# A GRU and attention recurrence on one core: other PSUM banks for z and r, other places for the seeds, no idle product

## The chip, the cores and the metric

The kernel runs on one core of a Trainium2 chip. Its time is device time in microseconds, the median of three runs. The profile is one further execution of the same program, with its own time.

## The reference

A DIEN model for 256 users with 200 history slots. A GRU runs over the embedded history (64 values a slot), attention scores compare each of its outputs with the target, and a second GRU (AUGRU), whose z gate is multiplied with the score, runs over the GRU's outputs. A small dense network follows. The two recurrences are what takes time:

```python
def step(h, inp):                       # GRU
    g, v = inp
    gh = h @ whh.T + bhh
    ...
    r = jax.nn.sigmoid(i_r + h_r)
    z = jax.nn.sigmoid(i_z + h_z)
    n = jnp.tanh(i_n + r * h_n)
    h_new = (1.0 - z) * n + z * h
    ...
def step(h, inp):                       # AUGRU, av is the attention score
    ...
    z = av * jax.nn.sigmoid(i_z + h_z)
    n = jnp.tanh(i_n + r * h_n)
    h_new = (1.0 - z) * h + z * n
```

`interests = GRU(hist)`, `att = softmax(MLP([q, k, q - k, q * k]))`, `hist = AUGRU(interests, att)`, then normalisation and three dense layers. All arithmetic is float32.

## The kernel before

The users are sorted by length and cut into four groups of 64 (`NG`, `S`). A *body* is eight time steps (`UN`), u = 0 to 7. Several recurrences run side by side: a phase says which. ALONE runs group 0's GRU on the lower 64 partitions and group 1's on the upper ones, 64 columns wide; SOFT_1 and the MIX phases are 128 columns wide, with GRUs of later groups beside AUGRUs of earlier ones; MIX_4 and SOFT_4 have two different weight sets side by side, so each product there is made in two halves of 64 columns; REST holds the last AUGRUs alone. The order of phases and their lengths come from four lengths read at run time: each engine loads them from `ends_i` with `Plan` (L284) and computes its loop bounds.

Five engines run hand-written programs that meet at semaphores. In a step TensorE (`one`, L726) makes four products: the r gate's with `keep_t` (L746) and with `v_t` (L748), and n's and z's with the state (L752, L754); `add_state` issues them at L644. The inputs' part of the gates is put into the PSUM banks ahead, for two steps at once, by *seeds* (`seed`, L629, issued at L638). A product is two instructions in the trace. r and n have two banks each, by pair of steps, z has one. The r and n seeds for the next pair are made in even steps (L774, L775), z's in odd steps, after a wait for `z_ok` (L780), which is set when ScalarE has read z out of the bank. Attention's first layer (two products, L657 and L658) lies in even steps, the second (L664), which waits for ScalarE's `att1`, in odd ones, and the third (L671) in u = 2. Fetched rows are transposed ("turned") at L611 in u = 1 and, for a second set, in u = 4. In ALONE, `keep_clock` (L681, L684) makes one more product of 256 columns in each even step, whose result nobody reads; eight more stand ahead of the first body.

ScalarE makes `r_t` (L942), `z_t` (L947), the attention's first activation in odd steps (L913) and `n_t` (L955), and files turned rows into `ring` (L859, L867). VectorE makes `m_t` (L1162), the sum in `bank_n` (L1168), in AUGRU phases `az_t` (L1175), `keep_t` (L1179), `v_t` (L1189) and the state (L1196), then the attention's share. The next step's r products need `keep_t` and `v_t`. GpSimd gathers rows of the embedding (L491): 12 gathers in an ALONE body, 16 in one of MIX_2 or MIX_3, each behind the turn that empties its place. SyncE moves the states into `ring` and the scores into `mult`.

Ahead of the loops the program sorts (products L588), zeroes `ring` on ScalarE (L839) and VectorE (L1073), turns the first rows (L691), seeds (L695), computes the target's queries (L698 to L704) and then loads the bounds (L705).

Of the kernel before, what the change touches and what calls it, by code (L numbers as in the profile page):

```python
# [11 lines left out]
ALU = mybir.AluOpType  # L12
# [14 lines left out]
NG = 4  # L27
# [15 lines left out]
class Phase:  # L43
# [11 lines left out]
    clock: bool = False  # L55
# [13 lines left out]
ALONE = Phase((GG,), False, S, 0, S, 0, first=("x1",), second=("x2",), clock=True)  # L69
ALONE_FIRST = replace(ALONE, second=("x22",))  # L70
# [13 lines left out]
def build_dien(nc, lens_row, lens_col, ints, dense, emb, gate_w, gate_b, att_w1, att_b1, att_w2, att_b2,  # L84
# [3 lines left out]
    with ctx:  # L88
# [106 lines left out]
        bank_r = [bank(f"bank_r{q}") for q in range(2)]  # L195
        bank_z = bank("bank_z")
# [4 lines left out]
        sort_bank = [bank_r[0], bank_r[1], bank_n[0], bank_n[1]]  # L201
# [274 lines left out]
        def _(pool):  # L476
# [11 lines left out]
                           allow_small_or_imprecise_dtypes=True).then_inc(s_consts, 1)  # L488

# [92 lines left out]
        def _(pe):  # L582
# [10 lines left out]
            for c in range(2):  # L593
                for k in range(2):
                    last = nc.tensor.transpose(bank_z[:, (2 * c + k) * P:(2 * c + k + 1) * P],
                                               perm[:, k, c * P:(c + 1) * P], ident[:, :])
# [32 lines left out]
            def seed(to, phase, g, x_of, first):  # L629

                for n, (mode, at, width) in enumerate(phase.parts):
# [6 lines left out]
                    mm(out_, gw[:, 6 * mode + g, :], x, start=first and n == 0, stop=True, skip_group_check=True)  # L638
# [56 lines left out]
            for to, g in ((bank_r[0], R_), (bank_z, Z_), (bank_n[0], N_)):  # L695
                seed(to, ALONE, g, lambda width: ticks(0, 0, 2, width), True)

            pe.wait_ge(s_target, 64)  # L698
            nc.tensor.transpose(bank_1[:, 0:P], target[:, :, :].rearrange("p c d -> p (c d)"),
                                ident[:, :]).then_inc(s_query, 1)  # L700
            pe.wait_ge(s_qcopy, 5)
            mm(bank_2[:, 0:4 * S], aw1[:, 0, :], query[:, :, :].rearrange("p k d -> p (k d)"), start=True,
               stop=True).then_inc(s_hq, 1)
            pe.wait_ge(s_hqs, 1)  # L704
            plan = Plan(pe)  # L705
            e = plan.e
# [19 lines left out]
            def one(phase, body, nxt=None):  # L726
# [9 lines left out]
                for u in range(UN):  # L736
# [9 lines left out]
                    add_state(bank_r[q], 0, phase, u, lambda mode: minus_r[:, mode, :], keep_t)  # L746
                    pe.wait_ge(v_ok, t1)
                    add_state(bank_r[q], 0, phase, u, lambda mode: gw[:, 6 * mode + 3 + R_, :],  # L748
# [5 lines left out]
                    add_state(bank_z, 0, phase, u, lambda mode: gw[:, 6 * mode + 3 + Z_, :], h).then_inc(z_mm, 1)  # L754
# [3 lines left out]
                    if u == 2 and phase.att_before:  # L758
                        att_layer3(phase.att_before, body + 1)
                    if u % 2 == 0:  # L760
# [6 lines left out]
                        tick, at = (u + 2, here) if u < UN - 2 else (0, then)  # L767
                        into = phase if u < UN - 2 else nxt
# [4 lines left out]
                        x_of = lambda width: ticks(at, tick, 2, width)  # L773
# [12 lines left out]
                    if u == 1 and phase.first:  # L786
# [21 lines left out]
            for k, rows_ in enumerate((P, P, D + ND)):  # L808
                pe.wait_ge(s_norm, k + 1)
                for m in range(2):  # L810
                    last = mm(bank_r[m][:, 0:B], w1_sb[0:rows_, k, m * P:(m + 1) * P], fnorm[k][0:rows_, :],
# [3 lines left out]
            for m in range(2):  # L815
                pe.wait_ge(s_h1c, m + 1)
                last = mm(bank_z[:, 0:B], w2_sb[:, m, :], h1[:, m, :], start=m == 0, stop=m == 1)
# [11 lines left out]
        def _(act):  # L829
# [13 lines left out]
            zero(0, 8).then_inc(s_zero, 1)  # L843
            zero(8, 8).then_inc(s_zero, 1)
            zero(16, 8).then_inc(s_zero, 1)
            act.wait_ge(s_permt, 1)
            for c in range(2):
                last = A(perm_t[:, c, :], bank_z[:, c * B:(c + 1) * B], ACT.Copy)
            last.then_inc(s_permc, 1)
            act.wait_ge(s_dt, 1)  # L850
            A(feat[2][D:D + ND, :], bank_2[0:ND, 0:B], ACT.Copy).then_inc(s_feat, 1)

# [20 lines left out]
            act.wait_ge(s_query, 1)  # L873
            act.wait_ge(s_setup, 1)
# [468 lines left out]
```

## Time and profile before

| | |
|---|---|
| timed runs, median (lowest to highest) | 1148.72 us (1146.28 to 1151.82) |
| the profiled execution's own time | 1141.1 us |
| its span, first to last instruction | 1139.4 us |
| TensorE busy (weight loads apart) | 959.3 us, 84% |
| VectorE, GpSimd, ScalarE busy | 756.1, 543.4, 534.9 us |
| chain that ended last | TensorE 66%, VectorE 14%, ScalarE 9%, issue 7% |
| mean granted TensorE clock | 0.969 |

Read from the updates of the state in the timeline, the stages lie so: setup to 43 us, ALONE (25 bodies) to 508, SOFT_1 to 532, MIX_2 (seven bodies) to 689, SOFT_2 to 717, MIX_3 (four) to 806, SOFT_3 to 837, MIX_4 to 866, SOFT_4 to 902, REST (11) to 1123, then the dense network.

How to read it: a row of the timeline has the start and length of an instruction (x2: both instructions of one product), its line, output and inputs, and in brackets how long its engine had been idle before it and what ended that. A row of stretches gives busy time and count of each engine, and PEclk, the granted clock as a share: 1.00 is 2.4 GHz, 0.50 is 1.2 GHz.

### The profile page before, as it was taken

To read this page: it belongs to the slowest core of one execution; us is meant where nothing else is said; L and a number is where in the kernel's file an instruction comes from. 1 tells how busy PE (TensorE), PEld (TensorE's weight loads), DVE (VectorE), ACT (ScalarE), POOL (GpSimd) and SP (SyncE) were. 2 spreads that over 40 slices of the span, in tenths; PEclk is the share of its full clock that TensorE was granted. 3 is DMA by queue.
4 is the path that set the end of the run, shared out by engine and by line. 5 is a ranking of instruction groups with operands and counts; after the bars stand their busy time and mean duration, and the time that the engine had idled before them with its cause. 6 is when DMAs were issued, how large, how long until landed. Compare 5 with 4: busy or idle time off the path is not lost.

```text
span 1139.4 us, 24751 instructions
## 1 busy us (share of the span) xinstructions
PE 959.3 (84%) x6245; PEld 834.1 (73%) x6245; DVE 756.1 (66%) x2916; ACT 534.9 (47%) x1689; POOL 543.4 (48%) x683
## 2 busy tenths in 40 slices
PE   4688888888888888888898897888798887888886
PEld 2588888888888888886777776777688755555554
DVE  7566666666666565667777777777666466666665
ACT  8255454454544454545454555455544243443442
POOL 4676676767666665736777647565550000000000
PEclk8799999999999999999999999999989699999998
DMA  4111111111111111111111111221160101001010
GB/s 123 15 30 24 24 25 24 25 24 30 25 27 24 25 24 24 25 22 30 31 26 31 29 26 28 37 42 30 30 41 20 26 19 37 18 20 35 18 37 0
DMA packets 103326, 32.84 MB, mean 29 GB/s; under 512 B 92979, under 2 KB 102644, under 8 KB 103284
## 3 DMA queue, kind: packets, MB, share of 16 engines
q1 hardware_dynamic: 86004, 23.49, 10.0%
q0 software_dynamic: 17280, 8.88, 6.3%
q8 instruction: 16, 0.26, 0.1%
q14 instruction: 26, 0.21, 0.1%
HBM read 21.10 MB, written 0.73 MB: 19 GB/s over the span
## 4 chain that ended last, share of the span: by engine, by line
PE 66%; DVE 14%; ACT 9%; issue 7%; POOL 2%; DMA 1%; DVEq 1%; POOLq 0%; SPq 0%; ACTq 0%
PE bank_r L644 18%; PE bank_z L638 7%; PE bank_n L644 7%; PE bank_z L644 6%; PE bank L684 5%; ACT z_t L947 4%; PE bank_r L638 4%; PE bank L657 4%; PE bank_n L638 4%; PE bank L658 4%; PE bank L664 4%; DVE m_t L1162 3%; ACT r_t L942 3%; DVE az_t L1175 2%; DVE keep_t L1179 2%
## 5 line engine op out<-in xcount | busy, mean ns | idle before, releaser
L491 POOL DMA_INDIRECT fetched<-emb,stage_idx x520 | 495.8, 953 | 154.2 <-issue 143.2
L942 ACT ACTIVATE r_t<-bank_r,bias_col 128x64 f32<-128x64 f32 (+1 forms) x432 | 144.4, 338 | 409.7 <-PE bank_r L644 409.5
L1162 DVE SCALAR_TENSOR_TENSOR m_t<-bank_n,bias_col,r_t 128x64 f32<-128x64 f32 (+1 forms) x432 | 134.6, 315 | 271.3 <-ACT r_t L942 249.2
L644 PE MATMUL bank_r<-keep_t,minus_r 128*128 128x64 f32 (+1 forms) x864 | 169.8, 282 | 59.3 <-DVE keep_t L1179 30.3
L644 PEld LDWEIGHTS bank_r<-keep_t,minus_r 128*128 128x128 f32 x864 | 135.3, 194 | 113.9 <-DVE keep_t L1179 80.0
L638 PE MATMUL bank_z<-ring,gw 128*128 (+1 forms) x434 | 126.6, 377 | 90.9 <-ACT z_t L947 90.9
L644 PE MATMUL bank_n<-state,gw 128*128 128x64 f32 (+1 forms) x864 | 178.0, 292 | 0.0
L947 ACT ACTIVATE z_t<-bank_z,bias_col 128x64 f32<-128x64 f32 (+1 forms) x432 | 144.4, 338 | 63.2 <-PE bank_z L644 35.2
L644 PE MATMUL bank_r<-v_t,gw 128*128 128x64 f32 (+1 forms) x864 | 170.1, 282 | 0.0
L644 PE MATMUL bank_z<-state,gw 128*128 128x64 f32 (+1 forms) x864 | 167.6, 280 | 0.0
L638 PEld LDWEIGHTS bank_z<-ring,gw 128*128 128x128 f32 x434 | 64.8, 190 | 124.9 <-ACT z_t L947 124.9
L1168 DVE SCALAR_TENSOR_TENSOR bank_n<-m_t,bias_col,bank_n 128x64 f32<-128x64 f32 (+1 forms) x432 | 136.8, 320 | 14.9
L955 ACT ACTIVATE n_t<-bank_n 128x128 f32<-128x128 f32 (+1 forms) x416 | 104.5, 251 | 82.7 <-DVE bank_n L1168 72.1
L644 PEld LDWEIGHTS bank_z<-state,gw 128*128 128x128 f32 x864 | 133.0, 196 | 0.0
L644 PEld LDWEIGHTS bank_r<-v_t,gw 128*128 128x128 f32 x864 | 132.3, 195 | 0.7 <-DVE v_t L1189 0.4
L644 PEld LDWEIGHTS bank_n<-state,gw 128*128 128x128 f32 x864 | 131.8, 194 | 1.0 <-DVE state L1196 0.2
L1196 DVE TENSOR_TENSOR state<-v_t,keep_t 128x128 f32<-128x128 f32 (+1 forms) x416 | 108.2, 260 | 14.6 <-DVE v_t L1189 0.2
L638 PE MATMUL bank_r<-ring,gw 128*128 (+1 forms) x434 | 106.9, 332 | 0.9 <-ACT ring L859 0.9
L638 PE MATMUL bank_n<-ring,gw 128*128 (+1 forms) x434 | 105.8, 329 | 0.0
L500 POOL COPY stage_idx<-table 128x4 uint32 (+1 forms) x133 | 26.9, 203 | 141.9 <-PE turn_bank L611 121.3
L684 PE MATMUL bank<-gw,ident 128*128 128x256 f32 x216 | 74.4, 435 | 8.8 <-DVE z_t L1065 8.8
L638 PEld LDWEIGHTS bank_n<-ring,gw 128*128 128x128 f32 x434 | 75.2, 197 | 5.5
(156 smaller groups left out, 1249.0 us busy)
## 6 DMA issues: line engine op xcount, KB each, us to landing
ring<-state SPq DMA_DIRECT2D x160, 64.0 KB
mult<-att_dram SPq DMA_DIRECT2D x72, 128.0 KB, 3.1
fetched<-emb,stage_idx POOLq DMA_INDIRECT x520, 2.3
gw<-gate_w SPq DMA_DIRECT2D x1, 768.0 KB, 5.5
aw<-att_w SPq DMA_DIRECT2D x2, 256.0 KB, 3.7
att_dram<-ring SPq DMA_DIRECT2D x4, 128.0 KB, 2.3
ring<-ints SPq DMA_DIRECT2D x1, 411.0 KB, 3.9
gw<-gate_w SPq DMA_DIRECT2D x2, 192.0 KB, 5.5
```

The source lines that it names most:

```text
L491: return nc.gpsimd.indirect_dma_start(out=dst, out_offset=None, in_=emb[:, :], in_offset=bass.IndirectOffsetOnAxis(ap=idx, axis=0))
L638: mm(out_, gw[:, 6 * mode + g, :], x, start=first and n == 0, stop=True, skip_group_check=True)
L644: last = mm(to[:, lo:lo + width], w_of(mode), h[:, at:at + width], start=False, stop=True, skip_group_check=True)
L657: mm(bank_1[:, 0:2 * width], aw1[:, 1, :], pair_of_states(p, width), start=True, stop=False)
L658: mm(bank_1[:, 0:2 * width], aw1[:, 3, :], qh[:, p % 2, 0:2 * width], start=False, stop=True).then_inc(s_l1, 1)
L684: mm(bank_[:, 0:2 * P], ident[:, :], gw[:, 0:2, :], start=True, stop=True, skip_group_check=True)
L942: last = A(r_t[:, at:at + width], bank_r[q][:, lo + at:lo + at + width], ACT.Sigmoid, bias=bias(mode, R_))
L947: last = A(z_t[:, at:at + width], bank_z[:, lo + at:lo + at + width], ACT.Sigmoid, bias=bias(mode, Z_))
L955: A(n_t[:, 0:w], bank_n[q][:, lo:lo + w], ACT.Tanh).then_inc(n_ok, 1)
L1162: last = v.scalar_tensor_tensor(m_t[:, at:at + width], bank_n[q][:, hn + at:hn + at + width], bias(mode, HN_), r_t[:, at:at + width], ALU. ...
L1168: last = v.scalar_tensor_tensor(to, m_t[:, at:at + width], bias(mode, N_), to, ALU.add, ALU.add)
L1196: v.tensor_tensor(after, v_t[:, 0:w], keep_t[:, 0:w], ALU.subtract).then_inc(state_ok, 1)
```

## The change

z gets two banks and r one. The z seed for the next pair is made in even steps, behind the attention's first layer, with no wait; the r and n seeds are made in odd steps, behind a wait for `r_ok`, which is set when ScalarE has read r. `keep_clock` goes, in the loops and ahead of them; 12 small products of the identity stand before the loads of the bounds. The last group's attention runs on 64 columns in SOFT_3, MIX_4 and SOFT_4. TensorE, ScalarE and VectorE load the bounds before they wait for the first rows, not after the queries. The target's queries are computed within body 0, which makes no attention product for a body before it. ScalarE zeroes `ring` in two pieces of 9 and later one of 8 units, GpSimd six units, VectorE none.

```diff
-    clock: bool = False
-ALONE = Phase((GG,), False, S, 0, S, 0, first=("x1",), second=("x2",), clock=True)
-ALONE_FIRST = replace(ALONE, second=("x22",))
+ALONE = Phase((GG,), False, S, 0, S, 0, first=("x1",), second=("x2",))
+ALONE_FIRST = replace(ALONE, att_before=0, second=("x22",))
...
-SOFT_3 = Phase((AG, AG), True, 2 * S, 2, 2 * S, 2, first=("x4",), reset=((1, 1),), soft=2)
-MIX_4 = Phase((AG, AA), True, 2 * S, 2, 2 * S, 2, first=("x4",))
-SOFT_4 = Phase((AG, AA), True, 0, 2, 2 * S, 2, reset=((1, 0),), soft=3)
+SOFT_3 = Phase((AG, AG), True, S, 2, 2 * S, 2, first=("x4",), reset=((1, 1),), soft=2)
+MIX_4 = Phase((AG, AA), True, S, 2, S, 2, first=("x4",))
+SOFT_4 = Phase((AG, AA), True, 0, 2, S, 2, reset=((1, 0),), soft=3)
...
-        bank_r = [bank(f"bank_r{q}") for q in range(2)]
-        bank_z = bank("bank_z")
+        bank_r = bank("bank_r")
+        bank_z = [bank(f"bank_z{q}") for q in range(2)]
...
+            nc.gpsimd.memset(ringf[:, 18 * RB:(RING - 8) * RB], 0.0).then_inc(s_zero, 1)
...
-            def keep_clock(bank_, n):
-
-                for _ in range(n):
-                    mm(bank_[:, 0:2 * P], ident[:, :], gw[:, 0:2, :], start=True, stop=True, skip_group_check=True)
-
+            for _ in range(12):
+                mm(bank_1[:, 0:P], ident[:, :], ident[:, :], start=True, stop=True)
+            plan = Plan(pe)
+            e = plan.e
             pe.wait_ge(s_setup, 1)
-            keep_clock(bank_1, 8)
...
                     if u % 2 == 0:
                         width = phase.att_before if u == 0 else phase.att
-                        if phase.clock:
-                            pe.wait_ge(s_a1, m)
-                            keep_clock(bank_1[:, 2 * P:4 * P], 1)
+                        if u == 2 and phase is ALONE_FIRST:
+                            pe.wait_ge(s_hqs, 1)
                         if width:
                             att_layer1(p, width, m)
...
-                        seed(bank_r[1 - q], into, R_, x_of, True)
-                        seed(bank_n[1 - q], into, N_, x_of, True)
+                        seed(bank_z[1 - q], into, Z_, x_of)
                     else:
                         width = phase.att_before if u == 1 else phase.att
-                        tick, at = (u + 1, here) if u < UN - 1 else (0, then)
-                        into = phase if u < UN - 1 else nxt
-                        pe.wait_ge(z_ok, t1)
-                        seed(bank_z, into, Z_, lambda width: ticks(at, tick, 2, width), True)
+                        pe.wait_ge(r_ok, t1)
+                        seed(bank_r, into, R_, x_of)
+                        seed(bank_n[1 - q], into, N_, x_of)
                         if width:
...
+                    if u == 0 and phase is ALONE_FIRST:
+                        target_queries()
...
-            zero(0, 8).then_inc(s_zero, 1)
-            zero(8, 8).then_inc(s_zero, 1)
-            zero(16, 8).then_inc(s_zero, 1)
+            zero(0, 9).then_inc(s_zero, 1)
+            zero(9, 9).then_inc(s_zero, 1)
...
+            act.wait_ge(s_table, NG)
+            act.wait_ge(s_misc, 1)
+            zero(RING - 8, 8)
+            plan = Plan(act)
...
-            link(v.memset(ringf[:, (RING - 8) * RB:], 0.0))
-
-            dve.wait_ge(s_hq, 1)
-            v.tensor_scalar(hq[:, :, :].rearrange("p k d -> p (k d)"), bank_2[:, 0:4 * S], ab1[:, :], None,
-                            ALU.add).then_inc(s_hqs, 1)
             plan = Plan(dve)
...
+                    if u == 1 and phase is ALONE_FIRST:
+                        query_part()
```

On TensorE, two steps of an ALONE body (u = 2 without the third layer, then u = 3). Before, behind u = 2's z product:

```order
L684 MATMUL bank_1<-gw,ident 128x256
L657 MATMUL bank_1<-state,aw1 128x128
L658 MATMUL bank_1<-qh,aw1 128x128
L638 MATMUL bank_r0<-ring,gw 128x128
L638 MATMUL bank_n0<-ring,gw 128x128
L644 MATMUL bank_r1<-keep_t,minus_r 128x64
L644 MATMUL bank_r1<-v_t,gw 128x64
L644 MATMUL bank_n1<-state,gw 128x64
L644 MATMUL bank_z<-state,gw 128x64
L638 MATMUL bank_z<-ring,gw 128x128
L664 MATMUL bank_2<-att1,aw2 128x128
```

The same place in the changed kernel:

```order
L657 MATMUL bank_1<-state,aw1 128x128
L658 MATMUL bank_1<-qh,aw1 128x128
L638 MATMUL bank_z0<-ring,gw 128x128
L644 MATMUL bank_r<-keep_t,minus_r 128x64
L644 MATMUL bank_r<-v_t,gw 128x64
L644 MATMUL bank_n1<-state,gw 128x64
L644 MATMUL bank_z1<-state,gw 128x64
L638 MATMUL bank_r<-ring,gw 128x128
L638 MATMUL bank_n0<-ring,gw 128x128
L664 MATMUL bank_2<-att1,aw2 128x128
```

Five products stood between the z product and the next keep product in the even step, and three do now; in the odd step it was two and is three.

On TensorE ahead of the first body, the end of the bounds' computation (register operations, shown as ISA) and what follows it. Before, where the queries (L699 to L702) stand ahead of it:

```order
L292 TENSOR_LOAD ends_i
L292 ISA x2
L1262 ISA x5
L1269 ISA
L1262 ISA x3
L644 MATMUL bank_r0<-keep_t,minus_r 128x64
```

In the changed kernel, where the 12 products of the identity (L682) stand ahead of it (L689 is the first turn):

```order
L291 TENSOR_LOAD ends_i
L291 ISA x2
L1264 ISA x5
L1271 ISA
L1264 ISA x3
L689 MATMUL turn_bank<-ident,fetched 128x128 x2
L638 MATMUL bank_r<-ring,gw 128x128
L638 MATMUL bank_z0<-ring,gw 128x128
L638 MATMUL bank_n0<-ring,gw 128x128
L644 MATMUL bank_r<-keep_t,minus_r 128x64
```

The bounds moved from behind the queries to ahead of the first turn, and the queries from here into body 0.

## Rows read from the trace of the kernel before

**Rows 1.** The page: a costly group (busy, mean ns, idle), and gathers' median landing.

```profile
L684 PE MATMUL bank<-gw,ident 128*128 128x256 f32 x216 | 74.4, 435 | 8.8 <-DVE z_t L1065 8.8
...
fetched<-emb,stage_idx POOLq DMA_INDIRECT x520, 2.3
```

**Rows 2.** Stretches: start:end, length, busy (count) of PE, PEld, DVE, ACT, POOL, PEclk, DMA.

```profile
100.00:200.00 100.00, 88.25 (x689) 83.18 (x690) 62.39 (x275) 49.80 (x182) 64.60 (x81) 1.00 0.15 25
```

**Rows 3.** Timeline of ALONE, an odd step and the even one behind it.

```profile
312.18 0.31 ACT L942 ACTIVATE r_t<-bank_r,bias_col 128x64 f32<-128x64 f32 x1 [1.15 <-PE bank_r L644]
...
312.99 0.49 PE L638 MATMUL bank_z<-ring,gw 128*128 x2 [0.40 <-ACT z_t L947]
...
313.38 0.49 PE L664 MATMUL bank<-att,aw 128*128 128x128 f32 x2
313.48 0.23 DVE L1189 TENSOR_TENSOR v_t<-z_t,n_t 128x64 f32<-128x64 f32 x1 [0.21 <-ACT n_t L955]
...
313.88 0.39 PE L644 MATMUL bank_r<-v_t,gw 128*128 128x64 f32 x2
...
314.55 0.65 PE L684 MATMUL bank<-gw,ident 128*128 128x256 f32 x2
...
315.55 0.23 DVE L1189 TENSOR_TENSOR v_t<-z_t,n_t 128x64 f32<-128x64 f32 x1 [0.16 <-ACT n_t L955]
...
316.10 0.39 PE L644 MATMUL bank_r<-v_t,gw 128*128 128x64 f32 x2
```

**Rows 4.** Timeline of VectorE: last state update of two successive bodies, ALONE, then MIX_2.

```profile
281.70 0.23 DVE L1196 TENSOR_TENSOR state<-v_t,keep_t 128x64 f32<-128x64 f32 x1
...
299.92 0.23 DVE L1196 TENSOR_TENSOR state<-v_t,keep_t 128x64 f32<-128x64 f32 x1
...
599.67 0.29 DVE L1196 TENSOR_TENSOR state<-v_t,keep_t 128x128 f32<-128x128 f32 x1
...
621.98 0.29 DVE L1196 TENSOR_TENSOR state<-v_t,keep_t 128x128 f32<-128x128 f32 x1
```

**Rows 5.** Stretches around a fall of the clock in ALONE, then one from SOFT_4.

```profile
351.90:355.30 3.40, 2.37 (x20) 2.05 (x19) 1.89 (x9) 1.07 (x5) 2.63 (x5) 1.00 0.05 10
355.30:358.70 3.40, 3.40 (x16) 3.22 (x16) 1.55 (x6) 0.84 (x3) 1.56 (x2) 0.50 0.30 53
358.80:362.10 3.30, 2.90 (x27) 2.76 (x25) 1.62 (x7) 1.77 (x7) 0.18 (x1) 1.00 0.00 0
...
881.10:904.80 23.70, 21.81 (x90) 19.82 (x90) 10.28 (x41) 7.50 (x27) 0.00 (x0) 0.50 0.07 16
```

**Rows 6.** Timeline of TensorE in the first step of ALONE, at clock 0.50.

```profile
44.21 0.63 PE L644 MATMUL bank_n<-state,gw 128*128 128x64 f32 x2
...
45.06 1.17 PE L684 MATMUL bank<-gw,ident 128*128 128x256 f32 x2
```

**Rows 7.** Stretches on both sides of the clock's rise in the first body.

```profile
37.90:48.10 10.20, 4.79 (x21) 4.62 (x21) 2.01 (x7) 0.84 (x3) 8.04 (x11) 0.50 0.09 15
48.20:58.00 9.80, 8.99 (x73) 8.49 (x72) 6.02 (x27) 5.05 (x18) 7.64 (x11) 1.00 0.16 26
```

**Rows 8.** Timeline ahead of ALONE and in body 0: ScalarE, GpSimd, TensorE.

```profile
2.23 20.85 ACT L839 ACTIVATE ring<-iota_p 128x8192 f32<-128x8192 f32 x3
...
32.07 0.19 POOL L500 COPY stage_idx<-table 128x4 uint32<-128x4 uint32 x1 [4.11 <-PE turn_bank L691]
...
43.31 0.68 PE L644 MATMUL bank_r<-keep_t,minus_r 128*128 128x64 f32 x2 [7.68 <-issue]
...
51.39 0.94 POOL L491 DMA_INDIRECT fetched<-emb,stage_idx  x1 [0.30 <-issue]
...
56.80 0.38 PE L611 MATMUL turn_bank<-ident,fetched 128*128 128x128 f32 x2
```

**Rows 9.** Timeline of MIX_2, the end of an even step.

```profile
602.62 0.28 DVE L1189 TENSOR_TENSOR v_t<-az_t,n_t 128x128 f32<-128x128 f32 x1
...
603.24 0.39 PE L644 MATMUL bank_r<-v_t,gw 128*128 128x128 f32 x2
```

More of the change, by code:

```diff
@@ L200, in build_dien @@
         bank_2 = bank("bank_2")
-        sort_bank = [bank_r[0], bank_r[1], bank_n[0], bank_n[1]]
+        sort_bank = [bank_z[0], bank_z[1], bank_n[0], bank_n[1]]
         att_dram = nc.dram_tensor("att_dram", [NG, ROWS, S], F32, kind="Internal").ap()
@@ L594, in _ @@
                 for k in range(2):
-                    last = nc.tensor.transpose(bank_z[:, (2 * c + k) * P:(2 * c + k + 1) * P],
+                    last = nc.tensor.transpose(bank_r[:, (2 * c + k) * P:(2 * c + k + 1) * P],
                                                perm[:, k, c * P:(c + 1) * P], ident[:, :])
@@ L627, in use_of, with seed @@
                 return n1 + 1, ((6, n1 + 1), (7, n1 + 1))
-            def seed(to, phase, g, x_of, first):
+            def seed(to, phase, g, x_of):
                 for n, (mode, at, width) in enumerate(phase.parts):
@@ L637, in seed @@
                         x = x.rearrange("p (t c) -> p t c", t=2)[:, :, at:at + width]
-                    mm(out_, gw[:, 6 * mode + g, :], x, start=first and n == 0, stop=True, skip_group_check=True)
+                    mm(out_, gw[:, 6 * mode + g, :], x, start=n == 0, stop=True, skip_group_check=True)
             def add_state(to, off, phase, u, w_of, h):
@@ L694, in _, with target_queries @@
             pe.wait_ge(s_filed["x1"], 2)
[L695 to L706, printed above, removed]
+            for to, g in ((bank_r, R_), (bank_z[0], Z_), (bank_n[0], N_)):
+                seed(to, ALONE, g, lambda width: ticks(0, 0, 2, width))
+            def target_queries():
+                pe.wait_ge(s_target, 64)
+                pe.wait_ge(s_feat, 1)
+                nc.tensor.transpose(bank_1[:, 0:P], target[:, :, :].rearrange("p c d -> p (c d)"),
+                                    ident[:, :]).then_inc(s_query, 1)
+                pe.wait_ge(s_qcopy, 5)
+                mm(bank_2[:, 0:4 * S], aw1[:, 0, :], query[:, :, :].rearrange("p k d -> p (k d)"), start=True,
+                   stop=True).then_inc(s_hq, 1)
             def filed_before(phase, body, n0, n1):
@@ L753, in one @@
                               h).then_inc(n_mm, 1)
-                    add_state(bank_z, 0, phase, u, lambda mode: gw[:, 6 * mode + 3 + Z_, :], h).then_inc(z_mm, 1)
+                    add_state(bank_z[q], 0, phase, u, lambda mode: gw[:, 6 * mode + 3 + Z_, :], h).then_inc(z_mm, 1)
                     m = body * 4 + (u // 2 + 1)
@@ L810, in _ @@
                 for m in range(2):
-                    last = mm(bank_r[m][:, 0:B], w1_sb[0:rows_, k, m * P:(m + 1) * P], fnorm[k][0:rows_, :],
+                    last = mm(bank_z[m][:, 0:B], w1_sb[0:rows_, k, m * P:(m + 1) * P], fnorm[k][0:rows_, :],
                               start=k == 0, stop=k == 2)
@@ L816, in _ @@
                 pe.wait_ge(s_h1c, m + 1)
-                last = mm(bank_z[:, 0:B], w2_sb[:, m, :], h1[:, m, :], start=m == 0, stop=m == 1)
+                last = mm(bank_r[:, 0:B], w2_sb[:, m, :], h1[:, m, :], start=m == 0, stop=m == 1)
             last.then_inc(s_h2, 1)
@@ L871, in _, with target_copies @@
                 file_pair(0, 0, 0, q).then_inc(s_filed["x1"], 1)
-            act.wait_ge(s_query, 1)
-            act.wait_ge(s_setup, 1)
-            for half, k, c, e_ in ((0, 0, 0, 0), (1, 0, 0, 1), (1, 1, 1, 0), (1, 2, 1, 1), (1, 3, 1, 0)):
-                A(query[half * D:(half + 1) * D, k, :], bank_1[c * D:(c + 1) * D, e_ * S:(e_ + 1) * S],
-                  ACT.Copy).then_inc(s_qcopy, 1)
-            plan = Plan(act)
-            e = plan.e
-            s2x2 = act.snap(plan.s2 * 2)
+            def target_copies():
+                act.wait_ge(s_query, 1)
+                for half, k, c, e_ in ((0, 0, 0, 0), (1, 0, 0, 1), (1, 1, 1, 0), (1, 2, 1, 1), (1, 3, 1, 0)):
+                    A(query[half * D:(half + 1) * D, k, :], bank_1[c * D:(c + 1) * D, e_ * S:(e_ + 1) * S],
+                      ACT.Copy).then_inc(s_qcopy, 1)
             def unit_slot(name, unit):
@@ L941, in one @@
                     for mode, at, width in phase.parts:
-                        last = A(r_t[:, at:at + width], bank_r[q][:, lo + at:lo + at + width], ACT.Sigmoid,
+                        last = A(r_t[:, at:at + width], bank_r[:, lo + at:lo + at + width], ACT.Sigmoid,
                                  bias=bias(mode, R_))
@@ L946, in one @@
                     for mode, at, width in phase.parts:
-                        last = A(z_t[:, at:at + width], bank_z[:, lo + at:lo + at + width], ACT.Sigmoid,
+                        last = A(z_t[:, at:at + width], bank_z[q][:, lo + at:lo + at + width], ACT.Sigmoid,
                                  bias=bias(mode, Z_))
@@ L955, in one @@
                     A(n_t[:, 0:w], bank_n[q][:, lo:lo + w], ACT.Tanh).then_inc(n_ok, 1)
+                    if u == 0 and phase is ALONE_FIRST:
+                        target_copies()
                     if u == 1 and phase.att_before:
@@ L1062, in _ @@
             link(v.memset(v_t[:, :], 0.0))
-            for k, free in enumerate((state_ok, v_ok, keep_ok, s_qh, s_a1, s_l2, s_low, s_high)):
+            for k, free in enumerate((state_ok, v_ok, keep_ok, s_qh, s_low, s_high, s_l1, s_l1q, s_a1, s_a1, s_l2, s_l2,
+                                      s_a2, s_l3, s_sc)):
                 v.memset(v_t[:, k:k + 1], 0.0).then_inc(free, 1)
```

26 lines of the change are left out of this document (14 added, 12 removed).

## The prediction

> **What bounds the kernel now.** I read the page's groups first. L684, the product `keep_clock`, has 216 instructions, two per product [rows 1]: 8 products stand at the start, so 100 stand in the loops, four a body, which makes 25 ALONE bodies of eight steps. The table of stretches then says what ALONE is like: from 100 to 200 us TensorE is busy 88.25 us of 100 at clock 1.00, GpSimd 64.60, VectorE 62.39 [rows 2]. So I laid one pair of steps out in order of time [rows 3]. Follow `v_t` there, the last thing that the next step's r gate needs. `v_t` started at 313.48 (0.23 long), and TensorE took it up at 313.88, 0.17 after its end. After the even step it started at 315.55, ended at 315.78 and was taken up at 316.10, 0.32 after its end, since TensorE still had L684, the attention and two seeds to go through. So an ALONE pair hangs on the chain r, m, n, v, and in its even half on TensorE's queue. A body of ALONE takes 18.22 us (299.92 less 281.70), one of MIX_2 22.31 (621.98 less 599.67) [rows 4].
>
> **The clock.** Four times in ALONE it fell for some 3 us, with L684 in place; one of the four stands in the table. TensorE was busy 2.37 of 3.40 us, with the turn of the body in it, then stood at 0.50 (1.2 GHz) and was busy all of 3.40 us, and came back to 1.00. A longer one begins in SOFT_4, where a step waits on the scores: from 881 to 905 us TensorE was busy 21.81 of 23.70 us, and the clock stayed at 0.50 until REST had begun [rows 5]. What the engine did in these two differs: in the short one it ran L684, 256 wide, the attention and two seeds of 128 columns beside the 64-wide products; in the long one 64-wide products were by far the most. Busy as it was, the clock did not come back there.
>
> **The change part by part, against the profiled execution (1141.1 us; its span is 1139.4).**
>
> *No idle product, seeds spread.* At 2.4 GHz a product of 64 or 128 columns takes TensorE 0.22 us from start to start, L684 some 0.49. The even step loses L684 and one seed, 0.71 us, and `v_t` waits no longer; what is late next is the chain itself, so a step falls to what it takes where TensorE was free, 2.0 to 2.1. The odd step gets the second seed, but its wait goes from `z_t` (the seed started at 312.99, after 0.40 idle) to `r_t`, which ends 0.45 earlier (312.18 and 0.31): two seeds of 0.22 are through by 313.1, and L664, which waits for `att1` in both kernels, still goes at 313.38 [rows 3]. Odd steps stay as they are. The first step of a body, where TensorE's sequencer comes through the loop, stays at 2.84, the one behind the two transposes at 2.17. Body: 2.84 + 2.17 + 6 × 2.02 = 17.1, a gain of 1.1 a body **if the clock holds**, and 6 us in all from the four dips. GpSimd's 12 gathers, 15.5 us a body, stay under it.
>
> *The same at 1.2 GHz.* There a product of 64 or 128 columns takes 0.43 us (44.21 to 45.06 is two of them) [rows 6]. An ALONE step then has seven products, 3.01 us, more than its chain (some 2.4 with the slower r product), so TensorE is the bound: 8 × 3.01 = 24.1, plus three transposes at half of 0.43 (0.64), the attention's third layer (0.43), and the turn of the body with the waits for `att1` (bounds 0 and 2 us, since the trace has no such body; I take 1.1, near the 0.84 by which the first step is longer now). A body is **26.3**, bounds 25.2 and 27.2: 8.1 more than now, 9.2 more than at 2.4 GHz.
>
> *Which of the two.* ALONE begins at 0.50 in the trace, behind 7.68 us of idle TensorE, and is at 1.00 after some ten products, L684 among them [rows 7, 8]. In the changed kernel the 12 products of L682 stand before the loads of the bounds, with some 14 us of waiting behind them, so ALONE begins at 1.2 GHz too. From there TensorE is full but narrow: four of seven products have 64 columns and none has 256. That lies between the stretch that came back and the one that did not [rows 5]. And if it were at 2.4 GHz, the turn of the body, at which it fell before, has less work around it now, not more. I take it that the clock stays down for ALONE. The Trainium skill (TensorE: Matmul & The Clock Gate, Part 1) puts it the same way round: "the default state is throttled, and activity releases the throttle". By that sentence work taken off TensorE endangers its clock; a kernel that kept the clock without it would be the first rival.
>
> *Bounds computed early, zeros and target queries moved.* The bounds are loaded under other waits, out of TensorE's 7.68 us before 43.31; VectorE's last memset goes to ScalarE. The first product could then come near 32.5: ScalarE's 18 units of zeros at 20.85 / 24 each end at 17.9, then copies 1.0, eight more units 6.9, the bounds 4.1 (GpSimd's idle time before 32.07, where it loads the same), filing 0.8, three seeds 1.3. But body 0 needs the second set of rows in its fifth step. Its last gather was issued at 51.39; GpSimd still loads its bounds in the same place and issues one gather each 1.25 us. With 2.3 to land they are there at 53.7, and they are turned at 56.80 now [rows 1, 8]. So the gain is cut to between 3 and 7; I take **4**, since the nearest row is the gather's. GpSimd's new memset of 6144 columns lies under its wait for the table. The Trainium skill (SBUF — State Buffer, Who interferes with whom) says that a VectorE copy or tensor_scalar in a two-port mode and a GpSimd instruction block each other whole. By it the sort's VectorE steps could wait for that memset, and the start would gain nothing; no run here shows it.
>
> *MIX and the rest.* In MIX an even step is late the same way: `v_t` of 602.62 (0.28) is taken up at 603.24, 0.34 after its end [rows 9]. Its four even steps lead to steps of 2.62, 3.13, 2.94 and 2.70 against 2.47 in REST; one 256-wide seed less (0.43) gives 0.15, 0.43, 0.43 and 0.23 back, 1.24, times 11 bodies 13.7. It cannot be much more: 16 gathers of 1.25 and four index copies hold GpSimd 20.6 us a body, of the 21.1 left. 64 attention columns for the last group touch eight pairs, where the chain binds as soon as TensorE is a little free: with the SOFT bodies 3.5. REST is on its chain (0, bound 3 gained). z's two banks give the even seed its place and cost nothing of themselves.
>
> *Sum.* From the fifth step of body 0 at 1.2 GHz: 24 × 26.3 + 4 × 3.05 = 643, against 24 × 18.22, four steps (8.2) and the dips (6), 451, now: +192. Less 4, 13.7 and 3.5, plus 1.7 until SOFT_1's wider products bring the clock back: +172, with the body's bounds 146 to 194. 1141 + 172 = 1313 for the profiled execution. The timed median was 7.6 above it, but a stage that stands at 0.50 throughout has no dips to vary by, and some stretches of ALONE may rise. I take **1305**, with 1275 to 1335 as its own range.
>
> **The rivals.** (1) *The clock comes back in ALONE's first bodies and holds but for dips*: 24 × 17.1 + 8.2 = 419 for 451 gives -32, then -4, -13.7, -3.5, and six dips of 1.5: 1141 - 53 + 9 = 1097, on the level of the median 1105. For it: each dip of ALONE so far was short, and shorter steps pack the products closer. Against it: it fell four times even with L684. This one ends on the other side. (2) *It goes up and down.* Each ALONE body at 1.2 GHz costs 9.2 over one at 2.4. Without any dip rival 1 is 1096 by the median, so six of the 24 bodies at 1.2 GHz bring the time of before; seven to 21 give 1160 to 1290. (3) *The wait only changes its name*: two seeds behind `r_t`, L664 and the transposes make odd steps late by what even ones gain, in ALONE and MIX, and the clock holds: 1141 - 4 - 3 = 1134, by the median 1142.
>
> **How the numbers follow.** Half clock throughout 0.49; up and down with more than six bodies 0.13; rival 1, with up to five bodies of rival 2, 0.32; rival 3 or the break-even itself 0.06. So slower by over 0.5% (about what a measurement of this kernel can tell from no change) 0.62, within it 0.06, faster 0.32. The 8-in-10 range reaches from 1100 to 1325: it leaves out the better part of rival 1 and the forecast's upper end.
>
> **What would show it.** The granted clock from 45 us to the end of ALONE: 0.50 by the forecast, 0.9 or more by rival 1, with a body of 26.3 or 17.1 us between state updates. TensorE's first step near 32.5, the first turn of the second set near 53. MIX bodies near 21.1. Seeds of z with no idle time before them, the r seed idle for `r_t` under 0.2 us. If ALONE stands at 0.50 but a body takes under 25, TensorE was not the bound there; if it stands at 1.00 and a body takes over 18, the odd step was.

## The result, and the profile after

The changed kernel takes 1097.67 us (median of 4 runs, 1093.79 to 1104.36) against 1150.27 us (1146.28 to 1155.22): a ratio of 0.957, 95% interval 0.952 to 0.962. It is faster, where 1305 was forecast. Rival 1 (1105 by the median) is the nearest to what happened. The profiled execution is the longest of the four, 1104.36 us, with a span of 1102.6.

The stretches answer to [rows 2, 5 and 7] (columns as there):

```profile
28.20:72.60 44.40, 36.12 (x161) 34.05 (x161) 21.42 (x86) 15.37 (x50) 32.22 (x42) 0.50 0.14 19
72.60:100.00 27.40, 26.68 (x194) 23.87 (x194) 18.85 (x83) 15.14 (x56) 19.50 (x25) 1.00 0.17 26
100.00:200.00 100.00, 96.08 (x687) 85.31 (x686) 66.92 (x293) 53.10 (x194) 70.10 (x87) 1.00 0.17 27
...
427.60:434.40 6.80, 6.80 (x34) 6.80 (x33) 3.00 (x12) 2.43 (x9) 2.51 (x5) 0.50 0.17 27
...
847.40:867.90 20.50, 18.99 (x78) 17.06 (x78) 8.94 (x37) 4.66 (x19) 0.00 (x0) 0.50 0.07 16
```

ALONE begins at 0.50, as forecast, but comes back at 72.6 us in its second body, with no wide product in it, and falls only once more in ALONE, for 6.8 us. The body is the 17.1 us worked out for 2.4 GHz. VectorE's last state updates of successive bodies, ALONE, then MIX_2, for [rows 4]:

```profile
186.28 0.23 DVE L1196 TENSOR_TENSOR state<-v_t,keep_t 128x64 f32<-128x64 f32 x1
...
203.35 0.22 DVE L1196 TENSOR_TENSOR state<-v_t,keep_t 128x64 f32<-128x64 f32 x1
...
590.15 0.30 DVE L1196 TENSOR_TENSOR state<-v_t,keep_t 128x128 f32<-128x128 f32 x1
...
611.45 0.31 DVE L1196 TENSOR_TENSOR state<-v_t,keep_t 128x128 f32<-128x128 f32 x1
```

17.07 us a body for 18.22, and 21.30 for 22.31. One pair of ALONE steps, for [rows 3]:

```profile
119.95 0.39 PE L638 MATMUL bank_z<-ring,gw 128*128 x2
...
120.53 0.23 DVE L1189 TENSOR_TENSOR v_t<-z_t,n_t 128x64 f32<-128x64 f32 x1 [0.23 <-ACT n_t L955]
...
120.81 0.43 PE L644 MATMUL bank_r<-v_t,gw 128*128 128x64 f32 x2
...
121.28 0.31 ACT L942 ACTIVATE r_t<-bank_r,bias_col 128x64 f32<-128x64 f32 x1 [0.86 <-PE bank_r L644]
...
121.64 0.49 PE L638 MATMUL bank_r<-ring,gw 128*128 x2
...
121.97 0.39 PE L638 MATMUL bank_n<-ring,gw 128*128 x2
```

Behind the even step `v_t` ends at 120.76 and TensorE has it at 120.81: 0.05 us for the 0.32 of before. The r seed starts 0.05 after `r_t` with no idle time.

Where the 36.8 us between the two spans went, by state updates (parts rounded): to the end of body 1, +2.4 (81.5 to 83.9 us); bodies 2 to 24, -29.8; MIX_2 and MIX_3, -12.0; the SOFT bodies and MIX_4 together, +2.9 (MIX_4 alone +3.3, 31.88 for 28.57); REST and the rest, -0.2.

The start, for [rows 8]. First VectorE and GpSimd in the kernel before, then VectorE, GpSimd and TensorE in the changed one:

```profile
3.16 0.29 DVE L989 TENSOR_SCALAR ring<-ring 128x256 int32<-128x256 int32 x1 [3.16 <-DMA lcol_i<-lens_col]
...
12.39 0.31 POOL L500 COPY stage_idx<-table 128x4 uint32<-128x4 uint32 x2 [9.62 <-DVE table L1024]
```

```profile
3.11 4.99 DVE L991 TENSOR_SCALAR ring<-ring 128x256 int32<-128x256 int32 x1 [3.11 <-DMA lcol_i<-lens_col]
...
2.73 5.21 POOL L488 MEMSET ring<- 128x6144 f32 x1
...
17.07 0.31 POOL L500 COPY stage_idx<-table 128x4 uint32<-128x4 uint32 x2 [9.12 <-DVE table L1026]
...
33.79 0.53 PE L644 MATMUL bank_r<-keep_t,minus_r 128*128 128x64 f32 x2
...
44.75 0.48 PE L611 MATMUL turn_bank<-ident,fetched 128*128 128x128 f32 x1 [3.40 <-DMA fetched<-emb,stage_idx]
```

The first step comes 9.5 us earlier. But VectorE's first instruction of the sort took 4.99 us, 0.29 before, and ended 0.16 after GpSimd's new memset; so the copy that the first gathers wait for stands 4.7 us later than before, and body 0 waits 3.40 us for gathered rows.

### The profile page after: what moved, and what is told of

The parts are those of the page before. It is cut to its first block, busy times and chain, and to the rows that moved or that the text cites. A ratio compares the mean times of both kernels' runs of the same rounds, so it can differ in the third digit from the quotient of the medians.

```text
span 1102.6 us, 24331 instructions
## 1 busy us (share of the span) xinstructions
PE 978.2 (89%) x6041; PEld 828.4 (75%) x6041; DVE 753.2 (68%) x2915; ACT 536.2 (49%) x1687; POOL 548.7 (50%) x684
## 4 chain that ended last, share of the span: by engine, by line
PE 66%; DVE 14%; issue 7%; ACT 5%; POOL 3%; DMA 2%; DVEq 1%; POOLq 0%; SPq 0%; ACTq 0%
PE bank_r L644 22%; PE bank_n L644 7%; PE bank_r L638 7%; PE bank_z L644 6%; PE bank L664 6%; PE bank L657 4%; PE bank_n L638 4%; DVE m_t L1162 4%; ACT r_t L942 4%; PE bank_z L638 4%; PE bank L658 4%; DVE az_t L1175 3%; DVE keep_t L1179 3%; POOL fetched L491 3%; DVE bank_n L1168 2%
## 5 line engine op out<-in xcount | busy, mean ns | idle before, releaser
L644 PE MATMUL bank_r<-keep_t,minus_r 128*128 128x64 f32 (+1 forms) x864 | 186.0, 302 | 86.9 <-DVE keep_t L1179 64.4
L644 PE MATMUL bank_n<-state,gw 128*128 128x64 f32 (+1 forms) x864 | 188.1, 304 | 0.0
L644 PE MATMUL bank_r<-v_t,gw 128*128 128x64 f32 (+1 forms) x864 | 178.1, 292 | 1.4
L644 PEld LDWEIGHTS bank_r<-v_t,gw 128*128 128x128 f32 x864 | 135.1, 199 | 12.8 <-DVE v_t L1189 7.9
L644 PEld LDWEIGHTS bank_z<-state,gw 128*128 128x128 f32 x864 | 135.8, 200 | 0.0
L638 PE MATMUL bank_r<-ring,gw 128*128 (+1 forms) x434 | 129.2, 384 | 1.0 <-ACT ring L861 0.9
L638 PE MATMUL bank_z<-ring,gw 128*128 (+1 forms) x434 | 107.1, 332 | 0.0
L664 PE MATMUL bank<-att,aw 128*128 128x128 f32 (+1 forms) x320 | 84.3, 346 | 0.1
L657 PE MATMUL bank<-state,aw 128*128 128x128 f32 (+1 forms) x320 | 82.4, 340 | 0.0
L638 PEld LDWEIGHTS bank_r<-ring,gw 128*128 128x128 f32 x434 | 67.3, 197 | 19.4 <-ACT r_t L942 3.7
```

The costliest lines, as they stand in the source:

```text
L638: mm(out_, gw[:, 6 * mode + g, :], x, start=n == 0, stop=True, skip_group_check=True)
L644: last = mm(to[:, lo:lo + width], w_of(mode), h[:, at:at + width], start=False, stop=True, skip_group_check=True)
L657: mm(bank_1[:, 0:2 * width], aw1[:, 1, :], pair_of_states(p, width), start=True, stop=False)
L664: mm(bank_2[:, 0:2 * width], aw2[:, p, :], att1[:, 0:2 * width], start=p == 0, stop=p == 3, skip_group_check=True).then_inc(s_l2, 1)
```

## The experiments

Times are medians, ratios stand against the kernel before, timed again beside each group of experiments (medians 1144.91 to 1150.27 us), so a few us between medians of two groups say little. Stretches and bodies are read from one execution of each kernel. The changed kernel is at 0.957 (0.952 to 0.962).

### The idle product alone

The kernel before, without the product:

```diff
-ALONE = Phase((GG,), ..., second=("x2",), clock=True)
+ALONE = Phase((GG,), ..., second=("x2",))
```

> The kernel before, with the idle product L684 left out of the loops and nothing else changed (the eight at the start stay). Theory A, the step of the prediction that failed: it is this wide product that brings TensorE's clock back and holds it. Then ALONE stands at 0.50 with bodies near 26, and the time is 1300 or more. Theory B: the products that remain, with shorter steps, carry the clock by themselves. Then ALONE stands at 1.00 behind its first bodies, v_t is no longer waiting after even steps, a body takes 17.1 to 17.4 us with the seeds in their old places, and the time is 1110 to 1135. Theory C: only the denser queue of the new order (z's seed alone in the even step) carries it: the clock goes up and down here, 1160 to 1290.

1120.13 us, 0.977 (0.971 to 0.984). Stretches of this kernel:

```profile
48.60:406.90 358.30, 312.97 (x2445) 291.33 (x2445) 239.41 (x1047) 189.92 (x693) 253.06 (x316) 1.00 0.18 27
...
406.90:424.00 17.10, 16.29 (x77) 15.92 (x76) 7.54 (x32) 5.36 (x20) 10.30 (x14) 0.50 0.17 24
```

The clock came back in the first body, as before, and held for 358 us without the wide product: theory A falls, and B holds in the main. Theory C falls for ALONE as a whole, yet one fall lasted 17.1 us here (3.4 each before), with another of 3.4 behind it. A body is 17.17 us (199.00 to 216.17 in the row of the state), so what ALONE gained at 2.4 GHz is nearly all the product's; spreading the seeds gives 0.1.

```profile
199.00 0.23 DVE L1196 TENSOR_TENSOR state<-v_t,keep_t 128x64 f32<-128x64 f32 x1
...
216.17 0.23 DVE L1196 TENSOR_TENSOR state<-v_t,keep_t 128x64 f32<-128x64 f32 x1
```

### The product put back into the new order

`keep_clock` is defined again as in the kernel before, here and in each kernel below that calls it.

```diff
                     if u % 2 == 0:
                         width = phase.att_before if u == 0 else phase.att
+                        if phase in (ALONE, ALONE_FIRST, ALONE_RESET, ALONE_LAST):
+                            pe.wait_ge(s_a1, m)
+                            keep_clock(bank_1[:, 2 * P:4 * P], 1)
```

> The changed kernel with one idle product of 256 columns back in each even step of ALONE. Theory A (the product lifts the clock): the rise comes near 48 us instead of 72.6 and the fall at 427.6 is gone; the product finds 0.4 to 0.5 us of room in the even step, a body stays at 17.1 to 17.5, time 1088 to 1104. Theory B (the product does nothing for the clock once it is up): the rise comes at 60 to 73, falls are as many as without it, body 17.1 to 17.5, time 1096 to 1106. Theory D (there is no room in the even step): a body takes 18.2 to 19, time 1120 to 1143.

1104.05 us, 0.961 (0.958 to 0.964): not told apart from the changed kernel.

```profile
62.90:499.70 436.80, 419.40 (x3088) 387.57 (x3088) 288.86 (x1247) 229.07 (x821) 299.90 (x374) 1.00 0.18 27
...
203.49 0.23 DVE L1204 TENSOR_TENSOR state<-v_t,keep_t 128x64 f32<-128x64 f32 x1
...
220.90 0.23 DVE L1204 TENSOR_TENSOR state<-v_t,keep_t 128x64 f32<-128x64 f32 x1
```

There is no fall in ALONE behind 62.9 us. That the product prevents the short ones is not shown: the kernel before had four with it, and two kernels below without it (GpSimd's memset put later, and the last one) have none either once the clock is up. It costs 0.34 us a body (17.41 against 17.07), some 8 in all, and a fall of 6.8 us costs 2.2. The rise came at 49.2, with a fall from 56.0 to 62.9; two kernels below without any product in ALONE rose at 51. That the product lifts the clock sooner is not shown.

### The seeds put back

The changed kernel with the banks of before and:

```diff
-                        seed(bank_z[1 - q], into, Z_, x_of)
+                        seed(bank_r[1 - q], into, R_, x_of)
+                        seed(bank_n[1 - q], into, N_, x_of)
                     else:
                         width = phase.att_before if u == 1 else phase.att
-                        pe.wait_ge(r_ok, t1)
-                        seed(bank_r, into, R_, x_of)
-                        seed(bank_n[1 - q], into, N_, x_of)
+                        pe.wait_ge(z_ok, t1)
+                        seed(bank_z, into, Z_, x_of)
```

> The changed kernel with r and n seeded in even steps and z behind z_ok in odd ones, and the banks as before; no idle product. By the prediction's sum for MIX, a MIX body goes back from 21.2 to 22.3 and costs 1.1 to 1.24 times 11, 12 to 14 us in all. Theory B1: in ALONE it was the product alone that made v_t wait, so a body stays at 17.1 to 17.3 and the time is 1108 to 1114. Theory B2: the second seed in the even step makes v_t wait there too, a body takes 17.5 to 18, and the time is 1118 to 1135.

1127.85 us, 0.981 (0.977 to 0.984): 30 us more, not the 14. The time lies in B2's range, but an ALONE body is 17.13, as B1 says. A MIX_2 body is 22.40:

```profile
588.04 0.29 DVE L1196 TENSOR_TENSOR state<-v_t,keep_t 128x128 f32<-128x128 f32 x1
...
610.44 0.29 DVE L1196 TENSOR_TENSOR state<-v_t,keep_t 128x128 f32<-128x128 f32 x1
...
418.30:435.30 17.00, 16.19 (x76) 15.81 (x74) 7.50 (x32) 5.23 (x20) 10.35 (x14) 0.50 0.16 23
```

That, over the eleven MIX bodies, is 11 of the 30. The others are the clock: bodies 1 and 2 take 6.6 us longer than in the changed kernel, bodies 21 and 22, with another fall of 17 us, 6.2, the SOFT bodies and MIX_4 some 6. In the old order without the product both falls in mid-ALONE lasted 17 us (here and in the first experiment); in the new order the one of the changed kernel lasted 6.8, as did those of five other kernels below. Why the new order climbs out sooner is not settled; at 1.2 GHz a step behind body 0 took up to 4.0 us in the old order and 3.3 in the new.

### GpSimd's memset behind the sort's first steps

```diff
+            pool.wait_ge(s_plain, 1)
             nc.gpsimd.memset(ringf[:, 18 * RB:(RING - 8) * RB], 0.0).then_inc(s_zero, 1)
```

> The changed kernel, with GpSimd's memset of ring put behind a wait for the sort's last VectorE step before its products (some 8.2 us instead of 2.7). Theory P (VectorE's first tensor_scalar, 4.99 us at L991 against 0.29 in the kernel before, was held by the memset that ran from 2.73 to 7.94): L991 takes 0.3, the sort's products start near 7.7 instead of 12.3, GpSimd's table copy stands near 13.5 instead of 17.07, the first step of ALONE comes 3 to 4.5 us earlier and the time falls by as much, 1092 to 1096. Theory Q (L991 was slow for another reason, such as ScalarE's zeros or the loads): L991 stays near 5, the copy stands at 17 or later and the time does not fall. If the memset now holds VectorE's reads of PSUM instead, the copy stands between 15 and 18.

1094.31 us, 0.954 (0.947 to 0.961).

```profile
3.12 0.29 DVE L992 TENSOR_SCALAR ring<-ring 128x256 int32<-128x256 int32 x1 [3.12 <-DMA lcol_i<-lens_col]
...
8.20 5.22 POOL L489 MEMSET ring<- 128x6144 f32 x1 [5.43 <-DVE ring L1009]
13.36 0.31 POOL L501 COPY stage_idx<-table 128x4 uint32<-128x4 uint32 x2
...
28.60 0.53 PE L645 MATMUL bank_r<-keep_t,minus_r 128*128 128x64 f32 x2
```

Theory P: the instruction takes 0.29 again, and the first step comes 5.2 us earlier still. The memset now runs beside VectorE's reads of PSUM, which keep their 0.74 us. The Trainium skill (SBUF — State Buffer, Who interferes with whom) says that VectorE and GpSimd share one port pair under an exclusive lock; both traces agree with it (4.99 us against 0.29). By the medians the gain of 3.4 us is not told apart; in this execution ALONE ended 12.3 us earlier, and longer falls in the SOFT bodies and MIX_4 (35.11 us for 31.88) took 6.0 of it back.

### The old start with the new loops

The banks, the seeds, the 64 columns and no product in the loops; everything ahead of the first body as in the kernel before.

> The changed kernel's loops (banks, seeds, no idle product in the loops, the last group on 64 columns) behind the start of the kernel before: bounds late, queries ahead of ALONE, zeros as before, eight wide products ahead of the first turn. Theory S (the new start's first step comes 9.5 us earlier, but all of it is lost by the end of body 1 to the held sort, the gathers and the half clock): body 1 ends near 79 against 83.9 in the changed kernel, and the time is 1091 to 1096, 2 to 5 us below it. Rival T (the new start is worth the 4 us of the prediction): body 1 ends later than 86 and the time is 1100 to 1104.

1095.47 us, 0.956 (0.952 to 0.960): theory S. Its first step, at 43.62, is 9.8 us later, and its body 1 ends at 79.37, 4.5 us earlier:

```profile
43.62 0.68 PE L644 MATMUL bank_r<-keep_t,minus_r 128*128 128x64 f32 x2 [8.18 <-issue]
...
79.14 0.23 DVE L1191 TENSOR_TENSOR state<-v_t,keep_t 128x64 f32<-128x64 f32 x1
```

The new start is worth nothing as it stands. How much it loses is not settled: three kernels below with the changed kernel's code up to the end of ALONE's second body (the last group on 128 columns, and both with products in the pauses) ended body 1 at 80.49, 82.89 and 80.33, since the clock rose at 51.2, 69.9 and 51.0 us instead of 72.6.

### Idle products in body 0's wait

```diff
+                        if phase is ALONE_FIRST:
+                            keep_clock(bank_1[:, 2 * P:4 * P], 4)
                         turn(phase.first, False, body, n0, n1)
```

> The changed kernel with four idle products of 256 columns in body 0, ahead of the turn for which TensorE waits 3.40 us. Theory A1 (the clock is down in bodies 0 and 1 because TensorE stood still there): the rise comes at 45 to 55 us instead of 72.6, body 1 takes 17.1 instead of 19.89 and the later steps of body 0 fall from 2.8 to 3.1 towards 2.0; ALONE ends 3 to 5 us earlier. Theory A2 (body 0 is bound by the second set of gathers): the rise comes early too, but body 0 still ends near 64 and only body 1 gains 2.5 to 3. Theory A3: the rise stays where it was, and nothing changes.

1098.29 us, 0.963 (0.956 to 0.970). The rise came at 44.0, body 1 took 16.71, and body 0 still ended at 63.57, as A2 says. What it saved waits for the second set, and in that wait the clock fell again, from 54.2 to 61.0. That body 1 owes its time to the products is not shown: two kernels without them here, which rose at 51, took 16.80.

```profile
55.00 0.47 PE L611 MATMUL turn_bank<-ident,fetched 128*128 128x128 f32 x1 [4.22 <-DMA fetched<-emb,stage_idx]
```

### The last group on 128 columns again

```diff
-SOFT_3 = Phase((AG, AG), True, S, 2, ...
-MIX_4 = Phase((AG, AA), True, S, 2, S, 2, ...
-SOFT_4 = Phase((AG, AA), True, 0, 2, S, 2, ...
+SOFT_3 = Phase((AG, AG), True, 2 * S, 2, ...
+MIX_4 = Phase((AG, AA), True, 2 * S, 2, 2 * S, 2, ...
+SOFT_4 = Phase((AG, AA), True, 0, 2, 2 * S, 2, ...
```

> The changed kernel with the last group's attention on 128 columns again in SOFT_3, MIX_4 and SOFT_4. By the prediction's sum (3.5 for the 64 columns) it costs 2 to 4 us. Rival: the narrower products are why MIX_4 stood at 0.50 for 6.8 us in the changed kernel (31.88 against 28.57 before); with the wide ones that fall is gone or shorter, MIX_4 takes 28 to 29.5, and the time is the same or up to 3 us lower.

1098.60 us, 0.963 (0.957 to 0.969): no difference in the total. MIX_4 took 29.52 with no fall in it, as the rival says; three of its steps took 3.53 to 3.60 where the 64 columns have 3.37 to 3.38. The changed kernel, and then this one:

```profile
803.00:809.90 6.90, 6.88 (x33) 6.88 (x33) 2.99 (x12) 1.74 (x7) 4.96 (x6) 0.51 0.93 71
...
788.50:843.00 54.50, 48.06 (x361) 43.71 (x362) 37.08 (x146) 25.02 (x86) 13.07 (x14) 1.00 0.40 31
```

The other kernels bear the rival out: MIX_4 fell to 0.50 in all six with 64 columns and no products in its pause (3.4 to 17.1 us), and in none of the three with 128. Only this pair differs in nothing else, so that the 64 columns bring the fall is likely, not shown.

### Products in the pauses

```diff
                         seed(bank_z[1 - q], into, Z_, x_of)
+                        if (phase is MIX_4 and u == 0) or (phase.soft >= 0 and u == 4):
+                            keep_clock(bank_n[1 - q], 5)
...
+                        if phase in (SOFT_2, SOFT_3):
+                            keep_clock(bank_1[:, 2 * P:4 * P], 4)
                         turn(phase.first, False, body, n0, n1)
```

> The changed kernel with idle products of 256 columns where TensorE waits 1.9 to 3.2 us in SOFT_1 to SOFT_4 and MIX_4: five behind z's seed of the fifth step of each SOFT body and of MIX_4's first, four ahead of the turns of SOFT_2 and SOFT_3. Theory W (it is these pauses that let the clock fall, and the falls, not the pauses, make those bodies long): the falls behind them are gone, MIX_4 takes 27 to 28.5 instead of 31.88, SOFT_4 29 to 31 instead of 35.28, SOFT_2 27 to 28.5 and SOFT_3 27 to 28.5, and the time falls by 8 to 14 us. Rival V: the clock falls there whatever stands in the pause, since the steps around it are thin; the time is the same or up to 3 us higher.

1089.52 us, 0.952 (0.947 to 0.958). TensorE in SOFT_4, in the changed kernel and then here, and the stretch from mid-ALONE to the end of REST:

```profile
848.50 1.12 PE L644 MATMUL bank_r<-keep_t,minus_r 128*128 128x64 f32 x4 [2.62 <-DVE keep_t L1179]
```

```profile
840.25 2.32 PE L684 MATMUL bank_n<-gw,ident 128*128 128x256 f32 x10
843.05 0.66 PE L644 MATMUL bank_r<-keep_t,minus_r 128*128 128x64 f32 x4 [0.47 <-DVE keep_t L1188]
...
418.10:1076.80 658.70, 587.35 (x3537) 483.23 (x3536) 476.63 (x1743) 315.67 (x966) 260.69 (x322) 1.00 0.18 29
```

Theory W: no fall from 418 to 1076 us; SOFT_4 takes 29.51 for 35.28, MIX_4 29.30 (28.5 at most was expected), SOFT_2 28.31, SOFT_3 28.01. The pause still costs itself; what follows it is no longer at half clock. The intervals of this kernel and the changed one overlap; the bodies' lengths show the difference.

### The same with narrow products

```diff
-                    mm(bank_[:, 0:2 * P], ident[:, :], gw[:, 0:2, :], ...)
+                    mm(bank_[:, 0:S], ident[:, :], ident[:, 0:S], ...)
...
-                            keep_clock(bank_n[1 - q], 5)
+                            keep_clock(bank_n[1 - q], 10)
...
-                            keep_clock(bank_1[:, 2 * P:4 * P], 4)
+                            keep_clock(bank_1[:, 2 * P:4 * P], 8)
```

> As the kernel with idle products in the pauses alone (1089.5), but each product of 256 columns is replaced by two of 64 columns, so that TensorE is busy about as long in the pause. Theory F (it is enough that TensorE doesn't stand still): no falls behind the pauses, MIX_4 29.3, SOFT_4 29.5, time 1086 to 1092. Theory N (the products' width counts, as the prediction took it for ALONE): the falls come back in part or whole, MIX_4 31 to 35, SOFT_4 33 to 35, time 1094 to 1100.

1086.90 us, 0.948 (0.945 to 0.952).

```profile
672.30:1071.50 399.20, 339.75 (x2069) 275.15 (x2068) 279.89 (x1019) 177.19 (x535) 83.81 (x102) 1.00 0.17 29
668.80:672.20 3.40, 3.40 (x13) 2.78 (x11) 2.52 (x9) 1.17 (x4) 2.78 (x4) 0.50 0.08 15
```

Theory F: MIX_4 28.38, SOFT_4 29.47, and in the SOFT bodies and MIX_4 one fall of 3.4 us, in SOFT_2. But for that fall, products of 64 columns held the clock in these pauses as those of 256 did, and the next kernel has a fall of 3.4 us with the wide ones.

### Together

The late memset, body 0's products and those in the pauses:

> The three together: GpSimd's memset behind the sort's VectorE steps, four idle products in body 0, idle products in the pauses of the SOFT bodies and MIX_4. If their gains add up (5 from the start, 2 to 5 from the first bodies, 8 to 14 from the pauses), 1074 to 1084. If body 0 is bound by its gathers and the pauses fall all the same, 1088 to 1096.

1084.10 us, 0.948 (0.942 to 0.953), at the upper end of what their sum would give: the clock fell at body 0's second wait, from 49.6 to 66.7 us, and for 3.4 us in MIX_4 (31.18 us), in spite of the products there. So, in addition:

```diff
+                        if phase is ALONE_FIRST:
+                            keep_clock(bank_n[1 - q], 5)
                         first_filed(phase, body, n0, n1)
                         turn(phase.second, True, body, n0, n1)
```

> The previous kernel (memset late, products in body 0's first wait and in the pauses), with five more idle products ahead of body 0's second turn, where TensorE waited 4.18 us and the clock fell again for 17 us. Theory: these falls stand behind that wait, as those in the SOFT bodies did behind theirs; bodies 1 and 2 take 16.8 and 17.1 instead of 18.78 and 19.43, and the time is 1078 to 1082. Rival: the clock falls in bodies 0 to 2 for something else (the wait of the body's turn, or a time from the start); 1083 to 1086.

1081.53 us (1078.73 to 1086.14), 0.944 (0.940 to 0.947): faster than both kernels, by 16 us (1.5%) than the changed one, with intervals apart. Bodies 1 and 2 take 16.97 and 17.10. A fall of 6.8 us, from 52.4 on, stays in body 0, behind the 2.04 us that are left of the wait; then the clock holds from the end of body 0 to the end of REST:

```profile
59.20:1066.10 1006.90, 922.27 (x5918) 780.19 (x5917) 709.69 (x2761) 498.94 (x1636) 506.52 (x629) 1.00 0.17 29
```

## Why the prediction was wrong, and where it was right

- **The step that failed is "Which of the two".** It read SOFT_4's long stretch at 0.50 [rows 5] as what full but narrow steps do to the clock, put ALONE beside it, and charged +192 us for it. ALONE ended 27.4 us earlier instead. Products of 64 and 128 columns brought the clock back there, at 72.6 us, and held it, for 358 us on end in the first experiment. They did not do so at once: behind 44.75 us TensorE waited only once, for 0.40 us, and the clock stayed at 0.50 to 72.6.

```profile
45.00:72.60 27.60, 27.20 (x127) 26.51 (x126) 12.45 (x49) 9.24 (x36) 19.45 (x25) 0.50 0.15 23
```

- So one full and narrow stretch at 0.50 did not say that a stage stays there. What ends such a stretch is open: the same code rose at 51.0, 51.2, 69.9 and 72.6 us in four kernels.
- What begins one is shown in part. In the changed kernel SOFT_4's begins in a pause of 2.62 us, and with 64-column products in the pause it does not come. The stretch that the prediction read, in the kernel before, has no such pause: TensorE waits 0.68 us at most in that SOFT_4, and ahead of the fall at 881.0 us

```profile
878.62 0.71 PE L638 MATMUL bank_z<-ring,gw 128*128 x4 [0.61 <-ACT z_t L947]
...
879.80 0.66 PE L644 MATMUL bank_r<-keep_t,minus_r 128*128 128x64 f32 x4 [0.48 <-DVE keep_t L1179]
```

- What began that one is open, as it is for the falls within ALONE (ahead of the changed kernel's, at 427.6, TensorE's longest wait is 0.64 us). The sentence of the Trainium skill (TensorE: Matmul & The Clock Gate, Part 1) quoted there agrees with the pauses that were filled: with products in them, the clock stayed at 1.00 from 418 to 1076 us. By itself it does not agree with the 27.6 us at 0.50 above, in which TensorE was at work nearly throughout.
- What was true in it: ALONE did begin at 0.50 (though TensorE waited 5.59 us behind the 12 products, not 14), and at 1.2 GHz a step without a turn or a query took 2.8 to 3.3 us where 3.01 was worked out. It took until 72.6, some one and a half bodies, to rise. The price of a step at 1.2 GHz was sized well; how many there would be was not.
- **No idle product, seeds spread**: 17.1 forecast, 17.07 measured; the odd step with its two seeds stayed as it was, so rival 3 falls. But in ALONE the gain is the product's, and 0.1 at most the seeds'.
- **MIX**: 13.7 forecast, 12.0 measured; body near 21.1, measured 21.30.
- **The start**: 4 forecast, -2.4 by the end of body 1, and -1.4 to +1.2 in the three kernels named above. The first step came at 33.79 (32.5 forecast; the terms given add up to 32.0), but the gathers did not stay where they were. The rule of the Trainium skill (SBUF — State Buffer, Who interferes with whom) cited there, by which the start would gain nothing, was the better one, and it stood outside the sum.
- **SOFT and the 64 columns**: 3.5 forecast; the SOFT bodies and MIX_4 took 2.9 us more, and the total is not told apart from that with 128 columns. The sum had no term for the clock there: with 64 columns MIX_4 fell to 0.50 (31.88 us for 28.57).
- **Rival 1** gave 1105 for 1097.67. It had been held down to 0.32 by four falls in ALONE "even with L684"; the first experiment shows that these were no sign of a clock about to stay down. That its number came so near is in part luck: it gave 1097 for the profiled execution, which took 1104.36 and in which its terms for the start and for SOFT had the wrong sign.

## What to carry to other kernels

Before half a clock is charged to a whole stage, look at that stage's own rows: here they had the clock back within the first body and after each of four falls, and were better evidence than a stretch of another stage. Then ask of each stretch at 0.50 what stands just ahead of it. In the new order without products in the pauses, each fall in the SOFT bodies and MIX_4 began in a pause of 1.0 to 3.2 us or within 2 us of its end, though not every such pause brought one. Idle products in the pause itself removed nearly all of them, and in SOFT_4 TensorE still waited 0.47 us behind them; one product in every other busy step of ALONE cost 0.34 us a body, and the total shows no saving. Work that is moved to an idle engine can stop its neighbour: a memset on GpSimd in the first 8 us cost the sort 4.7.

## What had not been expected of the hardware

- One VectorE instruction of 0.29 us took 4.99 beside a GpSimd memset of 5.21, while its reads of PSUM beside the same memset, 0.74 us for each two, were not stretched.
- The changed kernel's runs differ by their mean granted clock: 1104.36 us at 0.955, 1099.71 at 0.961, 1095.63 and 1093.79 at 0.966. The last kernel above runs at 0.978 to 0.989.
- TensorE stood at 0.50 from 45.0 to 72.6 us with a single wait of 0.40 us.
- With the same products, falls in mid-ALONE lasted 17 us in one order of the seeds and 6.8 us in the other.
